# Group-norm statistics of x by one instruction per two channel groups (512 elements) in place of one per group (256)

### Which function is being tuned?

```python
xn  = group_norm(x, G=32)                     # mean and variance of 2 channels over all 512*384 tokens
w   = softmax(layer_norm(z) @ w_z + b_z + INF * (mask - 1))     # over keys k, for 8 heads
mn  = layer_norm(xn) over the 64 channels
v   = mn @ w_v + b_v                          # 8 heads x 32
g   = sigmoid(mn @ w_g + b_g)
o   = einsum('hqk,skhc->sqhc', w, v)
out = x + (o * g) @ w_o + b_o
```

### Which lines change?

The elements of two neighbouring channel groups go interleaved into one bn_stats: the even places hold group g, the odd places group g + 1. Each instruction then reads 512 elements per partition and its six results are one triple for each of the two groups. A pass has 16 of these instructions in place of 32. The partial results that the final reduction reads are 32 x 12 in place of 32 x 24, each over 256 elements in place of 128. Loads, buffers, softmax work and the second stage are as they were.

```diff
-        xst = reg_a[:, 0:GRP * NX * 6].rearrange("p (g x s) -> p g x s", g=GRP, x=NX)
-        xst3 = reg_a[:, 0:GRP * NX * 6].rearrange("p (g x s) -> p g x s", g=GRP, s=3)
+        xst = reg_a[:, 0:GRP * NX * 3].rearrange("p (j x s) -> p j x s", j=GRP // 2, x=NX)
+        xst3 = reg_a[:, 0:GRP * NX * 3].rearrange("p (j x b s) -> p j b x s", j=GRP // 2, b=2, s=3)
...
-        tmp = reg_z[:, 0:GRP * NX * 2].rearrange("p (g x) -> p g x", g=GRP)
+        tmp = reg_z[:, 0:GRP * NX].rearrange("p (j b x) -> p j b x", j=GRP // 2, b=2)
...
-                cnt = 2 * NX
+                cnt, size = NX, 2 * XB
+
+                def by_pair(a):
+                    return gn[:, a, :].rearrange("p (j b) -> p j b", b=2)
...
-                link(dve.tensor_reduce(gn[:, 0, :], xst3[:, :, :, 1], axis=AX_X, op=ALU.add))
+                link(dve.tensor_reduce(by_pair(0), xst3[:, :, :, :, 1], axis=AX_X, op=ALU.add))
...
-                link(dve.tensor_tensor(tmp, xst3[:, :, :, 1], gn[:, 0, :].unsqueeze(2).broadcast_to([P, GRP, cnt]),
-                                       op=ALU.subtract))
+                link(dve.tensor_tensor(tmp, xst3[:, :, :, :, 1],
+                                       by_pair(0).unsqueeze(3).broadcast_to([P, GRP // 2, 2, cnt]), op=ALU.subtract))
                 link(dve.tensor_tensor(tmp, tmp, tmp, op=ALU.mult))
-                link(dve.tensor_reduce(gn[:, 2, :], tmp, axis=AX_X, op=ALU.add))
-                link(dve.tensor_reduce(gn[:, 3, :], xst3[:, :, :, 2], axis=AX_X, op=ALU.add))
+                link(dve.tensor_reduce(by_pair(2), tmp, axis=AX_X, op=ALU.add))
+                link(dve.tensor_reduce(by_pair(3), xst3[:, :, :, :, 2], axis=AX_X, op=ALU.add))
...
-                    for g in range(GRP):
-                        ins = dve.bn_stats(xst[:, g, bass.ds(i + m, 1), :].rearrange("p x s -> p (x s)"),
-                                           xch[:, :, g, :])
+                    for g in range(0, GRP, 2):
+                        ins = dve.bn_stats(xst[:, g // 2, bass.ds(i + m, 1), :].rearrange("p x s -> p (x s)"),
+                                           xch[:, :, g:g + 2, :].rearrange("p n g e -> p n e g"))
                         if weave and g == 12:
                             normalised(t - 1, 1)
```

More of the change, by code:

```diff
@@ L727, in group_norm @@
                 dve.wait_ge(zst_done, NB - 2)
-                link(dve.tensor_reduce(gn[:, 0, :], xst3[:, :, :, 1], axis=AX_X, op=ALU.add))
+                link(dve.tensor_reduce(by_pair(0), xst3[:, :, :, :, 1], axis=AX_X, op=ALU.add))
                 link(dve.tensor_scalar(gn[:, 0, :], gn[:, 0, :], 1.0 / cnt, None, ALU.mult))
                 dve.tensor_copy(gn[:, 1, :], gn[:, 0, :]).then_inc(gn_part, 1)
-                link(dve.tensor_tensor(tmp, xst3[:, :, :, 1], gn[:, 0, :].unsqueeze(2).broadcast_to([P, GRP, cnt]),
-                                       op=ALU.subtract))
+                link(dve.tensor_tensor(tmp, xst3[:, :, :, :, 1],
+                                       by_pair(0).unsqueeze(3).broadcast_to([P, GRP // 2, 2, cnt]), op=ALU.subtract))
                 link(dve.tensor_tensor(tmp, tmp, tmp, op=ALU.mult))
-                link(dve.tensor_reduce(gn[:, 2, :], tmp, axis=AX_X, op=ALU.add))
-                link(dve.tensor_reduce(gn[:, 3, :], xst3[:, :, :, 2], axis=AX_X, op=ALU.add))
-                link(dve.scalar_tensor_tensor(gn[:, 2, :], gn[:, 2, :], float(XB), gn[:, 3, :], ALU.mult, ALU.add))
+                link(dve.tensor_reduce(by_pair(2), tmp, axis=AX_X, op=ALU.add))
+                link(dve.tensor_reduce(by_pair(3), xst3[:, :, :, :, 2], axis=AX_X, op=ALU.add))
+                link(dve.scalar_tensor_tensor(gn[:, 2, :], gn[:, 2, :], float(size), gn[:, 3, :], ALU.mult, ALU.add))
                 dve.wait_ge(gn_mm, 1)
@@ L741, in group_norm @@
                 link(dve.tensor_tensor(gn[:, 3, :], gn[:, 3, :], gn[:, 3, :], op=ALU.mult))
-                dve.scalar_tensor_tensor(gn[:, 2, :], gn[:, 2, :], 1.0 / (cnt * XB), gn[:, 3, :],
+                dve.scalar_tensor_tensor(gn[:, 2, :], gn[:, 2, :], 1.0 / (cnt * size), gn[:, 3, :],
                                          ALU.mult, ALU.add).then_inc(gn_part, 1)
```

### Where does the old version spend its time?

The page is one execution under the profiler, slowest core; times in us unless marked ns, Lnnn a source line. Parts: engine busy times, 40 slices in busy tenths (PEclk is TensorE's granted clock), DMA queues, the critical chain, the costliest instruction groups (busy, mean ns, idle before and its releaser), DMA issues.

```text
span 3030.7 us, 158267 instructions
## 1 busy us (share of the span) xinstructions
PE 2878.2 (95%) x70202; PEld 2077.4 (69%) x70202; DVE 2244.3 (74%) x3533; ACT 1947.1 (64%) x3192; POOL 1735.2 (57%) x624
## 2 busy tenths in 40 slices
PE   6877759999999999999999999999999999999999
PEld 4555437777777777777777777777777777777776
DVE  7999976777777777777677777777777777777775
ACT  4665556666666666666666666666666666666665
POOL 4767666655555556555555665555556555555650
PEclk9998879999999999999999999999999999999999
DMA  8987711112222211222221112222211222221111
GB/s 348 392 329 324 303 43 55 51 60 66 66 66 66 63 58 45 66 66 66 66 66 55 53 58 66 66 66 66 66 55 45 66 66 66 66 66 55 49 58 39
DMA packets 213570, 286.79 MB, mean 95 GB/s; under 512 B 5366, under 2 KB 202104, under 8 KB 202248
## 3 DMA queue, kind: packets, MB, share of 16 engines
q1 hardware_dynamic: 211776, 276.84, 26.9%
q0 software_dynamic: 192, 0.59, 0.1%
q10 hardware_dynamic: 1032, 0.21, 0.0%
HBM read 227.29 MB, written 50.33 MB: 92 GB/s over the span
## 4 chain that ended last, share of the span: by engine, by line
PE 85%; DVE 9%; issue 3%; POOL 2%; ACT 0%; ACTq 0%; DVEq 0%; DMA 0%; POOLq 0%
PE pair L1036 50%; PE pair L1067 11%; PE pair L1052 11%; DVE reg_o L808 4%; PE pair L1091 4%; PE pair L1093 3%; PE pair L1092 3%; PE pair L1079 3%; DVE reg_a L825 3%; DVE reg_g L773 1%; POOL ln_rstd L488 0%; POOL reg_x L490 0%; POOL reg_g L306 0%; POOL reg_o L442 0%; PE pair L973 0%
## 5 line engine op out<-in xcount | busy, mean ns | idle before, releaser
L1036 PE MATMUL pair<-wth,reg_v 128*32 128x384 f16 x24576 | 1687.8, 327 | 4.5 <-issue 4.4
L628 ACT ACTIVATE reg_g<-pair,wback 128x384 f32<-128x384 f32 x1024 | 593.4, 580 | 835.6 <-PE pair L1052 835.3
L1036 PE MATMUL pair<-reg_w,reg_v 128*32 128x384 f16 x12288 | 1052.0, 326 | 1.7 <-issue 1.6
L897 DVE TENSOR_TENSOR reg_v<-pair,reg_v 128x512 f16<-128x512 f32 x768 | 530.5, 691 | 539.0 <-ACT reg_v L636 535.8
L1036 PEld LDWEIGHTS pair<-wth,reg_v 128*32 128x32 f16 x24576 | 675.5, 97 | 317.2 <-issue 9.3
L932 DVE TENSOR_TENSOR reg_g<-pair,reg_g 128x768 f16<-128x768 f32 x512 | 488.8, 955 | 126.4 <-ACT reg_g L660 121.5
L483 POOL TENSOR_TENSOR reg_x<-reg_x,ln_mean 128x1536 f32<-128x1536 f32 x64 | 176.8, 2762 | 670.5 <-DVE ln_mean L852 670.5
L908 DVE SCALAR_TENSOR_TENSOR pair<-pair,reg_g 128x768 f32<-128x768 f32 x512 | 494.9, 967 | 82.8 <-PE pair L1036 74.0
L636 ACT ACTIVATE reg_v<-pair 128x512 f16<-128x512 f32 x768 | 453.4, 590 | 1.1 <-PE pair L1067 1.1
L660 ACT ACTIVATE reg_g<-pair 128x768 f16<-128x768 f32 x512 | 415.2, 811 | 53.7 <-DVE pair L908 51.5
L1036 PEld LDWEIGHTS pair<-reg_w,reg_v 128*32 128x32 f16 x12288 | 341.5, 97 | 117.0 <-issue 3.2
(11 more groups left out here) (136 smaller groups left out, 4132.3 us busy)
## 6 DMA issues: line engine op xcount, KB each, us to landing
reg_v<-in_x SPq DMA_DIRECT2D x12, 4096.0 KB, 13.1
reg_x<-in_x SPq DMA_DIRECT2D x64, 768.0 KB, 5.2
reg_o<-in_x SPq DMA_DIRECT2D x64, 768.0 KB, 4.8
out<-reg_o SPq DMA_DIRECT2D x64, 768.0 KB, 7.1
reg_x<-in_L_conv_z SPq DMA_DIRECT2D x36, 1024.0 KB, 11.9
reg_z<-in_L_conv_z SPq DMA_DIRECT2D x36, 1024.0 KB, 12.4
mk<-in_L_conv_mask POOLq DMA_DIRECT2D x3, 192.0 KB, 2.9
reg_w<-in_L_conv_w_v ACTq DMA_DIRECT2D x1, 64.0 KB
```

Of the source, the lines that this page charges most:

```text
L628: act.activation(gate[:, s % 2, a, :], ps_g[:, 0:N], ACT.Sigmoid, scale=wback[:, 1:2]).then_inc(g_sb, 1)
L897: dve.tensor_tensor(vl[at].rearrange("p u n -> p (u n)"), ps_vx[i % 2][:, :], vh[at].rearrange("p u n -> p (u n)"), op=ALU.subtract).then_ ...
L1036: last = mm(ps_o[c % 2][32 * j:32 * j + 32, a, :], v[:, b, T * s + k, h * HC:(h + 1) * HC], w[:, k, h, :], start=k == 0 and n == 0, stop=k ...
```

### How fast was the old version?

| what | value |
|---|---|
| time, median of three | 3033.42 us |
| the profiled execution's own time | 3032.52 us |
| its span | 3030.7 us |
| TensorE matmul busy | 2878.2 us (95%) |
| VectorE busy | 2244.3 us (74%) |
| ScalarE busy | 1947.1 us (64%) |
| GpSimd busy | 1735.2 us (57%) |
| DMA moved | 286.79 MB, 95 GB/s over the span |

### What was expected?

VectorE was taken to bound the first stage: 11.4 us saved in 12 passes plus 2.0 us in the final reduction, less about 0.5 us in each of two softmax passes and 2 us for DMA, about 11 us net: 3022 us (3018 to 3030).

### What happened to the run time?

The edit hardly moved the run time (-0.41%).

The kernel after took 3021.87 us (median of 8 runs, 3017.70 to 3027.60), the kernel before 3034.23 us in the same comparison (8 runs). The ratio is 0.9959 with a 95% interval of 0.9951 to 0.9968, so the change saves 12.4 us by the medians and 9.7 to 14.9 us by the interval. The span of the profiled execution went from 3030.7 to 3019.8 us. The forecast was 3022 us.

What follows compares the result with a forecast made beforehand.

Steps and rivals of the forecast that it cites:

- The price of an instruction: x statistics, first stage: an instruction of 512 elements takes about 0.60 us, saving 0.95 us a pass, 11.4 us over 12.
- Nearly all of it reaches the end: First stage, ahead of everything else: what VectorE saves there should reach the kernel's end nearly whole.
- The final reduction: End of first stage: five operations go from 768 to 384 elements, saving 0.40 us each, 2.0 us together.
- The two passes with softmax work: First stage: VectorE waits for other engines in these passes, which takes back about 0.5 us of the saving in each.
- The DMA: First-stage loads, busy 97%, need 25.6 us a pass against VectorE's 25.4; waiting takes back about 2 us in all.
- The strongest way to the other side: x statistics: interleaved reading costs 1.25 ns per element, 0.70 us an instruction, kernel 3041 us; slower by over 0.2%: chance 0.04.

### Why was the prediction right, and where its terms were off?

**The main cause.** VectorE bounds the first stage, and the change takes away the fixed part of 192 VectorE instructions (16 in each of 12 passes) while the elements read stay the same. 32 instructions of 256 elements take 10.44 us and 16 of 512 take 9.49 us, so a pass goes from 26.39 to 25.46 us, and the kernel by the medians from 3034.23 to 3021.87 us. When two groups were interleaved as in the change, but in 32 instructions of 256 elements, the pass was back at 26.39 us and the kernel at 3035.46 us (ratio 1.0009, 1.0000 to 1.0019). When 16 instructions of 512 elements read the same places without interleaving, the ratio was 0.9961 (0.9947 to 0.9975), as in the change with 0.9959 (0.9951 to 0.9968), and the 16 instructions took 9.50 us. What the fixed part is spent on, starting an instruction or writing its six results, these runs don't separate.

**The price of an instruction: right.** The prediction took 0.27 us for 256 more elements from two reductions of different length, and with it 0.60 us for an instruction of 512 elements. The pace measured is 0.593 us (16 instructions in 9.49 us, from the start of the first to the start of what follows). From 0.326 us at 256 and 0.593 us at 512 elements follow 1.04 ns per element and a fixed part of 0.326 - 0.267 = 0.059 us; 192 of these are 11.3 us. The Trainium skill's "Vector Engine (DVE) Microarchitecture Reference", section 5.2, states for built-in operations with one or two sources 1.0417 ns per column (one element in each partition) and about 75 ns per instruction after queue overlap. The slope agrees with this trace's 1.04 ns, and the fixed part is smaller here, 59 ns.

**Nearly all of it reaches the end: right.** The prediction said so because the first stage stands ahead of everything else. The last softmax work starts 11.34 us earlier, and the rest of the span takes 2620.25 us before and 2620.69 us after.

**The final reduction: taken slightly too large.** Taken were 0.40 us for each of five operations, 2.0 us together. They went from 1.18, 1.17, 0.96, 0.95 and 1.16 us to 0.85, 0.84, 0.56, 0.55 and 0.84 us, 1.78 us together. The two that read contiguous places gave the 0.40 us. The three that read the partial results gave 0.32 to 0.33 us: their elements, half as many, now lie 24 bytes apart in place of 12, and with all 768 elements 24 bytes apart each of the three took 0.34 to 0.36 us longer than at 12 bytes. With the shorter reduction alone the result came 1.80 us sooner after the reduction's start, and the kernel's ratio was 1.000 (0.999 to 1.001).

**The two passes with softmax work: lost more than was taken off.** The prediction gave up 0.5 us in each. From the mask operation to the z statistics behind the x chunk they took before:

```profile
130.74 0.41 DVE L757 TENSOR_SCALAR mk<-mk 128x384 f32<-128x384 f32 x1
...
166.61 5.42 DVE L808 BATCH_NORM_STATS2 reg_o<-reg_z 128x6 f32<-128x256 f32 x16
...
251.08 0.41 DVE L757 TENSOR_SCALAR mk<-mk 128x384 f32<-128x384 f32 x1
...
287.26 5.41 DVE L808 BATCH_NORM_STATS2 reg_o<-reg_z 128x6 f32<-128x256 f32 x16
```

That is 35.87 and 36.18 us; in the kernel after it was 35.91 us (127.05 to 162.96) and 35.89 us (244.64 to 280.53). Of the 0.95 us saved in the x statistics nothing arrived in the first and 0.29 us in the second, so that about 1.6 us was lost in place of 1 us. In these passes VectorE subtracts six times ScalarE's copy of the softmax weights from the weights themselves, and a chain over GpSimd, TensorE and ScalarE sets when it may. The trace's chain that ended last, in the kernel after:

```profile
155.23 2.75 POOL reg_g L306
...
158.03 1.13 PE pair L977 x4
...
159.18 0.61 ACT wth L559
...
159.81 0.70 DVE reg_w L800
```

VectorE waited 0.98 us before that subtraction, and 1.7 us for ScalarE in all such passes of the first stage, against 0.2 us before. With half of the tokens left out of the x statistics it waited 4.86 and 4.82 us before the first of the six subtractions. With a z chunk's statistics moved ahead of the fourth subtraction the second pass got 0.89 us shorter and the first only 0.16 us, as a wait of 0.70 us came up before its first subtraction.

**The DMA: taken for 2 us, and it cost nothing.** The step that failed is the reading of the DMA's busy share of 97% (60 to 120 us, kernel before) as a floor: 97% of 26.39 us, 25.6 us, was held to be what the loads need for a pass. In the change a pass took 25.46 us, at 415 GB/s and a busy share of 1.00, and no statistics instruction waited for a load. The floor showed when half of the tokens were left out of the x statistics: then VectorE waited up to 3.31 us for the x chunk and a pass took 24.63 us at 428 GB/s. The 10.49 MB of a pass thus went through in 26.39, 25.46 and 24.63 us at busy shares of 0.97, 1.00 and 1.02: a share near 1 did not mean that the loads could go no faster.

**The sum.** The change gives 9.58 us in the twelve passes and 1.79 us in the final reduction, 11.37 us. The prediction had 11.4 us in the passes, less 1 us for the softmax work and 2 us for the DMA, and 2.0 us in the reduction. That adds up to 10.4 us, which it called about 11 us. Its 0.95 us for a pass is rounded up as well: 16 times (0.326 + 0.27) us is 9.54 us, 0.90 us less than 10.44 us, and 10.8 us over 12 passes. So that the total is close is partly luck: 2 us too much was taken off for the DMA, about 0.6 us too little for the softmax passes, and the reduction was taken 0.2 us too large, with the rounding on top. The medians differ by 12.4 us and the spans by 10.9 us. The interval of the ratio, 9.7 to 14.9 us, holds the 11.4 us of the trace.

**The strongest way to the other side** was that interleaved reading, 8 bytes apart, costs 1.25 ns per element. It didn't happen: 16 interleaved instructions took 9.49 us, and 16 that read adjacent places 9.50 us. The time given for it, 3041 us, is a little high: 9 us more less 2 us on 3033.42 us is 3040.4 us.

### What carries over to other kernels?

Where an engine is busy without a gap, count its instructions as well as its elements: fewer and longer ones save the fixed part, which is read from the pace from start to start of instructions of one kind, not from their mean duration. A busy share of the DMA near 100% isn't a floor while nobody waits for a load; take the floor from bytes over the rate of a run in which somebody does. In passes where another chain ends last, such a saving is lost unless other work fills the wait, and filling one wait can leave another: here that brought back 0.89 us in one pass and 0.16 us in the other.

### What did the runs show of the hardware that was not expected?

- bn_stats with the four values of two groups read in interleaved order, 8 bytes apart, runs at the pace of reading them as they lie (0.593 and 0.594 us for 512 elements). The z statistics alternate between places 512 bytes apart and have nearly the pace too: 16 of them from 70.80 to 76.14 us in the kernel after, 0.334 us for 256 elements, against 0.326 us for x in the kernel before.
- A tensor_reduce is less tolerant. 768 contiguous values took 0.953 us, 768 values 12 bytes apart 1.177 us and 768 values 24 bytes apart (in the kernel with two groups interleaved in 32 instructions) 1.541 us, so that a step of 24 bytes adds (1.541 - 0.953) / 768 = 0.77 ns per element. The Trainium skill says in "Vector Engine (DVE) Microarchitecture Reference", section 5.2, that a port has its full rate only while elements come in runs of at least two adjacent 4-byte words that start on an 8-byte boundary. These reductions agree with it in that they lose pace, while the bn_stats here, with neighbours 8 or 512 bytes apart, kept nearly all of theirs. For bn_stats the measurement decides. Why the two differ wasn't tried.
- The loads moved 428 GB/s from HBM over 60 us when VectorE waited for them, where a busy share of 97% had gone with 403 GB/s in the kernel before.
